# A mixture-of-experts kernel with attention: two experts' slots of a late batch scattered ahead, and the tile table, tile 0's cast and batch 3's ranks in another order

## Chip, cores and metric

The kernel runs on one core of a Trainium2 chip. The metric is device microseconds of one launch. The kernel before has a median of 884.2 us over three runs (883.07, 884.2 and 886.65).

## What is computed

There are 4 batches of 512 tokens with 512 values each, and a context of 128 values a token. A first layer adds to x an adjacency made from x and from the context; a second adds a mixture of 16 experts with 4 chosen a token.

```
sim   = mean over 4 heads of Q K^T, with Q, K from ctx          # 512 x 512 for each batch
A     = sigmoid(sim) where sim is among the largest 153 of its row, else 0
x     = x + (1 - g) * layernorm(x) + g * (A + A^T) / 2          # g = sigmoid(gamma_raw)
t     = layernorm(x)                                            # 2048 tokens
top   = 4 largest of t @ router^T + router_bias ; score = softmax(top)
for each expert e: gate, up = even and odd columns of t @ gate_up[e] + its bias, limited at 7
                   out += score * ((up + 1) * gate * sigmoid(1.702 * gate) @ down[e] + its bias)
x     = x + out
```

## The kernel before

The five engines (TensorE or PE, VectorE or DVE, ScalarE or ACT, GpSimd or POOL, and SyncE or SP, which only issues DMAs) each run a list of instructions written out by hand, and meet on semaphores. Each engine takes its own list in order, so the order in the code is the order of the work. SP's transfers share one hardware queue, ScalarE has another, and GpSimd issues the indirect transfers, one for 128 rows.

**The head, about 0 to 200 us.** For batches 0 to 3 the kernel computes scores, finds the rows' thresholds by a search, forms x, normalises it, and routes. The last part of a batch in DVE's list (L1152 to 1220) takes the router's logits, the four best experts of each token (`best_i`, `ek`), their one-hot rows `hot`, running counts `before`, and from TensorE's `rank` (L751) the position of each token in its expert, `posk`. `slot_i` is the row of the table `slot_rows` in HBM in which the token's number and score go: expert e owns the rows from 2048 e on. `payload` holds number and score. POOL writes them with 16 indirect scatters a batch (`scatter`, L388 to 396; each 128 rows of 8 bytes). Rows nobody writes hold a pad token whose row of x is zero. `norm` (ACT, L545) makes the normalised rows, which SP stores in `xn_rows` (L322).

**The loop over tiles, from about 196 us.** A tile is 128 consecutive slots of one expert. Each needs its slot rows (`gslot` for the gather, `aslot` for the adding store), a gather of 128 rows of `xn_rows` into `xg` (POOL, `gather`, L423), then on TensorE four transposes (`tr_x`), on ACT a rounded copy `xh` (`high_x`), on DVE the rest `xl` (`low_x`), 24 products of gate and up in two halves of 12 (`gate_up`, L859), DVE's `gate` (L1041) and ACT's sigmoid giving `hb`, four transposes (`tr_h`), `hh` and `hl`, 12 products of `down`, ACT's scaling by the score into `yb`, and POOL's adding store into the output (`add`, L432). Step T on TensorE is: first half of tile T, `tr_h` of T-1, `tr_x` of T+1, second half of T, `down` of T-1 (L872 to 892). POOL's step T gathers tile T+3 and adds T-1.

**Which tile is what.** Tiles 0 to 3 (`FROZEN`) are the first 512 slots of expert 0, and are closed after batch 2: what batch 3 sends to expert 0 goes behind them. So they run before batch 3's slots are known, and their slot loads wait for the 48 scatters of batches 0 to 2 (L317). From tile 4 on a table that DVE makes from the counts (L1223 to 1267, `table_words`) says for each tile its expert, its slots, and when the next expert's weights are split into high and low parts. SP loads the words to `tile_tab` (L334); its slot loads for tiles 4 to 6 (L341) wait for the table and for all 64 scatters. ACT loads the slots from tile 7 on (L610). A weight chunk is 768 KB of an expert's four; the next expert's are loaded (`load_half`, L294) into one raw buffer, each when the one before has landed and DVE has freed its place.

**The stretch that the change touches** (185 to 250 us) in the lists of before: POOL ends batch 2's scatters, gathers tiles 0 to 3 (L447), does batch 3's 16 scatters (L449), then gathers 4 to 6 and adds 0 to 2 in turn. TensorE: `rank(EARLY)`, `tr_x(0, 0)`, step 0 (L894 to 897). ACT: `norm(3)`, exponentials, `high_x(0, 0)` (L601, 686). DVE: batch 3's routing with `low_x(0, 0)` behind `payload` (L1204), the counts, `low_x(1, 1)`, four bias additions, three table instructions, `gate(0, 0, 0)` (L1240), then the remaining 19 table instructions (L1269).

Of the kernel before, what the change touches and what calls it, by code (L numbers as in the profile page):

```python
# [30 lines left out]
TILES = -(-(TOKENS * TOP_K // P + E - 1 + FROZEN) // UNROLL) * UNROLL  # L31
SLOTS = E * TOKENS
GU = 2 * D
# [18 lines left out]
def xattn_moe_kernel(nc, x, ctx_in, wq, wk, gamma_raw, rw, rb, gup, gupb, dwn, dwnb, out):  # L52
# [18 lines left out]
    with ctx:  # L71
# [36 lines left out]
        payload = sb("payload", [P, NT * TOP_K, 2], u32)  # L108

# [122 lines left out]
        for name in ("const_in", "ctx_in_s", "ctx_rest_in", "pad_out", "pool_c", "dve_c", "rsum_ps", "zeroed", "bd_in", "bd_high", "bd_split", "dense_high", "dense_split", "wT_ps", "wT_done", "gam_done",  # L232
# [4 lines left out]
                     "payload_done", "scat", "chain", "words_done", "cnt_read", "table_in", "table_done", "guess_done", "counted", "moved", "ok_done", "ok_ps",  # L237
# [35 lines left out]
        def _(sp):  # L273
# [20 lines left out]
            def load_half(e, h, bias_at, trio=0, j=0):  # L294
# [4 lines left out]
                for c in range(HALF * h, HALF * (h + 1)):  # L299
                    if c % HALF:  # L300
                        if not isinstance(e, int):
                            sp.wait_ge(done, 3 * RAW[h] * trio + at)
                        elif e:
                            sp.wait_ge(done, at)
# [9 lines left out]
            for b in range(NB):  # L314
                rows = slice(b * N, (b + 1) * N)
                if b == EARLY:
                    sp.wait_ge(S["scat"], 16 * RT * TOP_K * EARLY)  # L317
# [13 lines left out]
            load_half(1, 1, 1)  # L331
# [4 lines left out]
            sp.wait_ge(S["scat"], 16 * RT * TOP_K * NB)  # L336
# [5 lines left out]

            for e in range(2, min(4, E)):
# [12 lines left out]
        def _(pool):  # L356
# [31 lines left out]
            def scatter(batches, count):  # L388
                for k in range(scattered[0], min(scattered[0] + count, batches * RT * TOP_K)):
                    if k == 0:  # L390
                        pool.wait_ge(S["pad_out"], 48)
                    if k % (RT * TOP_K) == 0:
                        pool.wait_ge(S["payload_done"], k // (RT * TOP_K) + 1)
                    pool.indirect_dma_start(slot_d, bass.IndirectOffsetOnAxis(slot_i[:, k:k + 1], 0),  # L394
                                            payload[:, k, :], None).then_inc(S["scat"], 16)
                    scattered[0] += 1

# [21 lines left out]
            scatter(EARLY, NT * TOP_K)  # L419
# [29 lines left out]
            scatter(NB, NT * TOP_K)  # L449
            pool.wait_ge(S["xn2_out"], 16 * NB)  # L450
            pool.wait_ge(S["acc_out"], 16 * NB)
            for T in range(1, FROZEN):
                gather(T + 3, (T + 3) % UNROLL)
                add(T - 1, T - 1)
# [17 lines left out]
        def _(act):  # L472
# [117 lines left out]
            for b in range(NB):  # L590
# [10 lines left out]
                norm(b)  # L601
# [57 lines left out]
            def step(T, k):  # L659

                offs = 0
                if not known(T, FROZEN):
                    own, offs = word(act, 0, T), word(act, 1, T)
                    load_slots(field(act, offs, "slots_3"), (k + 3) % UNROLL, gslot, gslot_in)
# [20 lines left out]

            exponentials(EARLY)
            high_x(0, 0)
# [14 lines left out]
        def _(pe):  # L702
# [190 lines left out]

            rank(EARLY)  # L894
            tr_x(0, 0)
# [412 lines left out]
```

## Time and profile before

| | |
|---|---|
| median of three runs | 884.2 us |
| the profiled execution itself | 887.75 us |
| its span, first to last instruction | 885.9 us |
| mean granted TensorE clock | 0.904 of full |
| busy: TensorE, VectorE, ScalarE, GpSimd | 773.9, 595.6, 402.9, 313.2 us |
| tiles run (gate additions) | 72 |
| indirect scatters of slots | 64, 65.2 us on GpSimd |

Busy times are the sums of an engine's instructions and say nothing of who waited. In a timeline an idle time in brackets stands ahead of an instruction with the one that ended it. A pair "4.33 x6" is the time from the first start to the last end of six like instructions. TensorE's weight loads (PEld) lie beside its products.

### The profile page before, as it was taken

The page shows a single profiled execution, that of the slowest core. Times are in us where ns is not written, and L with a number is a line of the kernel's source. Part 1 is how long each engine was busy: PE and PEld are TensorE (multiplying, and loading weights), DVE is VectorE, ACT ScalarE, POOL GpSimd, SP SyncE. Part 2 cuts the span into 40 slices and gives each one's busy share as a digit, 9 for nine tenths or more (in the row PEclk, how much of TensorE's full clock was granted, in tenths as well). Part 3 has the DMA queues.
Part 4 walks back from the last instruction along what each step waited for, and adds up shares of the span by engine and source line. Part 5 has one row for each costly group of instructions (what it writes and reads, how often), then busy time and mean ns, then how long its engine had stood idle before and what let it go on. Part 6 is the DMA issues. An engine that isn't in the chain of part 4 may idle for free.

```text
span 885.9 us, 16747 instructions
## 1 busy us (share of the span) xinstructions
PE 773.9 (87%) x3566; PEld 625.9 (71%) x3567; DVE 595.6 (67%) x1068; ACT 402.9 (45%) x663; POOL 313.2 (35%) x352
## 2 busy tenths in 40 slices
PE   5464647369999999999999999999999999999993
PEld 2134336357788888788888878878788878888882
DVE  3679789796657557667575767766766586775541
ACT  2998797641425225425253342543452254352221
POOL 1330656766333323233232323323333224232231
PEclk9765565558999999999999999999999999999997
DMA  8501121246674634575546647467646453823231
GB/s 282 205 0 43 54 36 61 49 125 198 155 178 103 169 61 107 171 208 126 157 107 169 180 92 227 112 178 209 181 123 189 72 172 80 226 51 63 54 59 31
DMA packets 70706, 112.06 MB, mean 126 GB/s; under 512 B 29894, under 2 KB 32198, under 8 KB 70598
## 3 DMA queue, kind: packets, MB, share of 16 engines
q1 hardware_dynamic: 32454, 74.22, 24.9%
q0 software_dynamic: 18416, 36.53, 21.2%
q10 hardware_dynamic: 19728, 0.15, 1.2%
q8 instruction: 34, 0.56, 0.3%
q14 instruction: 74, 0.61, 0.2%
HBM read 84.05 MB, written 28.90 MB: 127 GB/s over the span
## 4 chain that ended last, share of the span: by engine, by line
PE 72%; ACT 11%; issue 5%; POOL 5%; DVE 2%; DMA 2%; ACTq 1%; DVEq 1%; SPq 0%; POOLq 0%
PE gate_up_ps L853 40%; PE bank L853 22%; PE bank L835 3%; PE bank L843 3%; ACT marks L519 3%; POOL slot_rows L394 3%; ACT bgu L519 3%; PE bank L737 1%; ACT x_sb L532 1%; PE gate_up_ps L742 1%; ACT A L529 1%; DMA xg<-xn_rows,gslot 1%; ACT xn L550 1%; ACT w L656 1%; ACT L529 1%
## 5 line engine op out<-in xcount | busy, mean ns | idle before, releaser
L853 PE MATMUL gate_up_ps<-w,xh 128*128 (+1 forms) x1152 | 363.7, 397 | 1.5 <-DVE xl L1033 1.5
L853 PEld LDWEIGHTS gate_up_ps<-w,xh 128*128 128x128 f32 x1152 | 212.0, 189 | 42.6 <-issue 1.9
L438 POOL DMA_INDIRECT out_dram<-yb,aslot x72 | 133.9, 1859 | 280.5 <-ACT yb L637 240.7
L853 PE MATMUL gate_up_ps<-w,xl 128*128 (+1 forms) x576 | 226.2, 393 | 0.0
L853 PE MATMUL bank<-w,hh 128*128 (+1 forms) x576 | 180.6, 395 | 7.5 <-DVE hl L1038 6.6
L630 ACT ACTIVATE sg<-gc 128x512 f32<-128x512 f32 x72 | 45.6, 634 | 219.7 <-DVE gc L1048 219.7
L429 POOL DMA_INDIRECT xg<-xn_rows,gslot x75 | 76.0, 1014 | 177.8 <-DMA gslot<-slot_rows 157.4
L1044 DVE TENSOR_TENSOR gu<-gate_up_ps,bgu 128x1024 f32<-128x1024 f32 x72 | 88.1, 1224 | 68.3 <-PE gate_up_ps L853 68.1
L853 PEld LDWEIGHTS bank<-w,hh 128*128 128x128 f32 x576 | 107.9, 189 | 36.0 <-issue 14.3
L1038 DVE TENSOR_TENSOR hl<-bank,hh 128x512 fp32r<-128x512 f32 x72 | 49.6, 688 | 117.4 <-ACT hh L624 117.4
L853 PEld LDWEIGHTS gate_up_ps<-w,xl 128*128 128x128 f32 x576 | 108.7, 189 | 23.6
L624 ACT CAST hh<-bank 128x512 fp32r<-128x512 f32 x72 | 42.2, 587 | 160.1 <-PE bank L843 158.9
L1075 DVE TENSOR_TENSOR w<-raw_w,w 128x1536 f32 x56 | 96.0, 1755 | 26.2 <-issue 17.3
L853 PE MATMUL bank<-w,hl 128*128 (+1 forms) x288 | 112.7, 391 | 0.0
L656 ACT CAST w<-raw_w 128x1536 f32 x56 | 79.9, 1474 | 6.9 <-issue 5.9
L394 POOL DMA_INDIRECT slot_rows<-payload,slot_i x64 | 65.2, 1019 | 20.6 <-issue 19.0
L853 PEld LDWEIGHTS bank<-w,hl 128*128 128x128 f32 x288 | 54.5, 189 | 11.2
L637 ACT ACTIVATE yb<-bank,aslot 128x512 f32<-128x512 f32 x72 | 49.6, 689 | 24.2 <-PE bank L853 18.6
L1033 DVE TENSOR_TENSOR xl<-bank,xh 128x512 fp32r<-128x512 f32 x73 | 49.7, 681 | 4.9 <-ACT xh L617 4.9
L1052 DVE SCALAR_TENSOR_TENSOR h<-uc,gc 128x512 f32<-128x512 f32 x72 | 49.9, 693 | 2.7 <-DVE uc L1049 0.2
L1058 DVE TENSOR_TENSOR hb<-h,sg 128x512 f32<-128x512 f32 x72 | 49.9, 692 | 2.7
L835 PE MATMUL bank<-ident,xg 128*128 128x128 f32 x292 | 44.4, 275 | 1.4 <-DMA xg<-xn_rows,gslot 1.4
(209 smaller groups left out, 802.7 us busy)
## 6 DMA issues: line engine op xcount, KB each, us to landing
raw_w<-_L_ffn_gate_up_proj_dram SPq DMA_DIRECT2D x64, 512.0 KB, 4.5
raw_w<-in_L_ffn_down_proj_dram SPq DMA_DIRECT2D x64, 256.0 KB, 5.7
bgu<-n_gate_up_proj_bias_dram SPq DMA_DIRECT2D x16, 512.0 KB
x_sb<-in_x_dram SPq DMA_DIRECT2D x4, 1024.0 KB, 11.6
xn_rows<-xn SPq DMA_DIRECT2D x4, 1024.0 KB, 5.9
out_dram<-x_sb SPq DMA_DIRECT2D x4, 1024.0 KB, 6.1
xg<-xn_rows,gslot POOLq DMA_INDIRECT x75, 3.8
out_dram<-yb,aslot POOLq DMA_INDIRECT x72, 4.9
```

Of the source, the lines that this page charges most:

```text
L394: pool.indirect_dma_start(slot_d, bass.IndirectOffsetOnAxis(slot_i[:, k:k + 1], 0), payload[:, k, :], None).then_inc(S["scat"], 16)
L429: pool.indirect_dma_start(xg[:, k, :], None, xn_d, bass.IndirectOffsetOnAxis(gslot[:, k, 0:1], 0)).then_inc(gathered[k], 16)
L438: pool.indirect_dma_start(out_v, bass.IndirectOffsetOnAxis(aslot[:, k, 0:1], 0), yb[:, k % 2, :], None, bounds_check=TOKENS - 1, oob_is_er ...
L519: nc.scalar.activation(marks[b % 2][:, r, :], sim[:, b % 2, r, :], ACT.Sign, bias=nguess[:, b % 2, r:r + 1], accum_out=signs[:, b % 2, r:r ...
L656: nc.scalar.copy(w[:, bass.ds(buf, 1), 0, c, :].rearrange("p a d -> p (a d)"), raw_w[:, c, :]).then_inc(S["hi_done"], 1)
L835: last = T_(ps_x[:, c * P:(c + 1) * P], xg[:, k, c * P:(c + 1) * P], ident[:])
L853: last = nc.tensor.matmul(out_ps, lhs[:, rows], w[:, bass.ds(buf, 1), part, c, cols].rearrange("p a d -> p (a d)"), start=(m == 0), stop=( ...
L1033: V.tensor_tensor(xl[:, k % 2, :], ps_x[:], xh[:, k % 2, :].bitcast(fp32), ALU.subtract).then_inc(S["xl_done"], 1)
L1044: V.tensor_tensor(gu[:], psG[k % 2][:], bgu[:, bass.ds(bias, 1), :].rearrange("p a d -> p (a d)"), ALU.add).then_inc(S["gu_read"], 1)
L1052: V.scalar_tensor_tensor(out=h1[:], in0=uc[:], scalar=1.0, in1=gc[:], op0=ALU.add, op1=ALU.mult).then_inc(S["gated"], 1)
L1058: V.tensor_tensor(hb[:, k % 2, :], h1[:], sg[:], ALU.mult).then_inc(S["h_done"], 1)
L1075: V.tensor_tensor(w[:, bass.ds(buf, 1), 1, c, :].rearrange("p a d -> p (a d)"), raw_w[:, c, :], w[:, bass.ds(buf, 1), 0, c, :].rearrange(" ...
```

## The change

Three things are altered together.

1. For batch 2 the slots of expert 0, and for batch 3 those of experts 0 and 1, are scattered by extra transfers of their own: one for each 128 tokens and expert, 4 and 8 in all. A token that did not choose the expert gets a row number beyond the table (`FAR`), and the transfer has a bounds check that leaves such rows out. The regular 16 scatters of these batches have the same check and leave out what the extra ones wrote. The loads of tiles 0 to 3's slots then wait for the four (`first_2`), the loads for tiles 4 to 6 for the eight (`first_3`), and only ACT's load for tile 8 waits for all. The table is built so that expert 1 has at least four tiles, hence tiles 4 to 7 belong to expert 0 or 1.
2. DVE makes all of the table ahead of tile 0's gate. SP issues the next expert's fourth weight chunk after the table and the three slot loads rather than before them.
3. `tr_x(0)` comes ahead of batch 3's ranks on TensorE, `high_x(0)` ahead of the exponentials and these ahead of `norm(3)` on ACT, and `low_x(0)` ahead of the one-hot rows on DVE. POOL spreads the remaining scatters of batches 2 and 3 between the gathers and the adds of the first tiles.

```diff
-TILES = -(-(TOKENS * TOP_K // P + E - 1 + FROZEN) // UNROLL) * UNROLL
+SECOND = 4
+TILES = -(-(TOKENS * TOP_K // P + E - 1 + FROZEN + SECOND - 1) // UNROLL) * UNROLL
+FAR = float(1 << 20)
...
@@ SyncE
                 if b == EARLY:
-                    sp.wait_ge(S["scat"], 16 * RT * TOP_K * EARLY)
+                    sp.wait_ge(S["scat"], 16 * RT * TOP_K * (EARLY - 1))
+                    sp.wait_ge(S["first_2"], 16 * RT)
...
             sp.wait_ge(S["lo_done"], HC)
-            load_half(1, 1, 1)
+            load_half(1, 1, 1, only=0)
             sp.wait_ge(S["words_done"], 1)
...
-            sp.wait_ge(S["scat"], 16 * RT * TOP_K * NB)
+            sp.wait_ge(S["first_3"], 16 * RT * 2)
             for T in range(1, UNROLL):
...
+            load_half(1, 1, 1, only=1)
@@ GpSimd
+                    within = {} if k < RT * TOP_K * (EARLY - 1) else dict(bounds_check=SLOTS - 1, oob_is_err=False)
                     pool.indirect_dma_start(slot_d, bass.IndirectOffsetOnAxis(slot_i[:, k:k + 1], 0),
-                                            payload[:, k, :], None).then_inc(S["scat"], 16)
+                                            payload[:, k, :], None, **within).then_inc(S["scat"], 16)
...
+            def scatter_first(ready, rows, done):
+                pool.wait_ge(S["first_done"], ready)
+                for i in rows:
+                    for r in range(RT):
+                        pool.indirect_dma_start(slot_d, bass.IndirectOffsetOnAxis(first_i[:, i, r:r + 1], 0),
+                                                first_pay[:, i, r, :], None, bounds_check=SLOTS - 1,
+                                                oob_is_err=False).then_inc(S[done], 16)
...
-            scatter(EARLY, NT * TOP_K)
+            scatter_first(1, (0,), "first_2")
+            scatter(EARLY, 6)
...
             for T in range(FROZEN):
                 gather(T, T)
-            scatter(NB, NT * TOP_K)
+            scatter(EARLY, 5)
+            scatter_first(2, (1, 2), "first_3")
+            scatter(EARLY, NT * TOP_K)
+            scatter(NB, 2)
             pool.wait_ge(S["xn2_out"], 16 * NB)
+            gather(FROZEN, 0)
             pool.wait_ge(S["acc_out"], 16 * NB)
-            for T in range(1, FROZEN):
-                gather(T + 3, (T + 3) % UNROLL)
-                add(T - 1, T - 1)
+            add(0, 0)
+            scatter(NB, 5)
+            gather(FROZEN + 1, 1)
+            scatter(NB, 4)
+            add(1, 1)
+            scatter(NB, 5)
+            gather(FROZEN + 2, 2)
+            add(2, 2)
@@ ScalarE
-                norm(b)
+                if b < EARLY:
+                    norm(b)
...
+                    if isinstance(T, int) and T == FROZEN + 1:
+                        act.wait_ge(S["scat"], 16 * NT * TOP_K)
                     load_slots(field(act, offs, "slots_3"), (k + 3) % UNROLL, gslot, gslot_in)
...
+            high_x(0, 0)
             exponentials(EARLY)
-            high_x(0, 0)
+            norm(EARLY)
             routed(EARLY)
@@ TensorE
+            tr_x(0, 0)
             rank(EARLY)
-            tr_x(0, 0)
@@ VectorE
+                if b == EARLY:
+                    low_x(0, 0)
                 link(V.tensor_copy(ek[:], best_i[:, :, 0:TOP_K]))
+                ahead = max(0, b + 2 - EARLY)
+                at = slice(0, 1) if b < EARLY else slice(1, 3)
+                if ahead:
+                    send(V.tensor_scalar(skip[:], ek[:].rearrange("p r k -> p (r k)"), ahead - 0.5, FAR, ALU.is_lt, ALU.mult))
...
+                if ahead:
+                    link(V.tensor_tensor(first_v[:, :, :, 0:ahead], hot[:, :, :, 0:ahead],
+                                         score[:].unsqueeze(3).broadcast_to([P, RT, TOP_K, ahead]), ALU.mult))
+                    send(V.tensor_reduce(first_pay[:, at, :, 1].bitcast(fp32).rearrange("p e r -> p r e"),
+                                         first_v[:, :, :, 0:ahead].rearrange("p r k e -> p r e k"), AX.X, ALU.add))
                 dve.wait_ge(S["rank_ps"], b + 1)
...
+                if ahead:
+                    send(V.scalar_tensor_tensor(out=first_pos[:, :, 0:ahead], in0=onehot[:, :, 0:ahead], scalar=-FAR,
+                                                in1=pos[:, :, 0:ahead], op0=ALU.mult, op1=ALU.add))
...
+                if ahead:
+                    V.tensor_scalar(first_i[:, at, :].rearrange("p e r -> p r e"), first_pos[:, :, 0:ahead], FAR, None,
+                                    ALU.add).then_inc(S["first_done"], 1)
...
-                link(V.tensor_copy(slot_i[:, sl], posk[:].rearrange("p r k -> p (r k)")))
+                if ahead:
+                    link(V.tensor_tensor(slot_i[:, sl], posk[:].rearrange("p r k -> p (r k)"), skip[:], ALU.add))
...
-                if b == EARLY:
-                    low_x(0, 0)
...
+            link(V.tensor_scalar(til[:, 1:2], til[:, 1:2], float(SECOND), None, ALU.max))
...
-            gate(0, 0, 0)
...
             table_words()
+            gate(0, 0, 0)
             step(1, 1)
```

`load_half` gets an argument `only` that issues one of its two chunks. The four scratch tensors `first_i`, `first_pay`, `first_pos` and `first_v`, and `skip`, are small and new.

## Rows read from the trace of the kernel before

**Rows 1.** the page's first part: engine, busy us, share of the span, instructions
```profile
PE 773.9 (87%) x3566; PEld 625.9 (71%) x3567; DVE 595.6 (67%) x1068; ACT 402.9 (45%) x663; POOL 313.2 (35%) x352
...
```

**Rows 2.** the chain of waits, 120 to 330 us: start, us, what
```profile
...
192.16 3.83 DMA xg<-xn_rows,gslot
...
198.64 5.33 PE gate_up_ps L853 x12
...
233.78 2.76 PE gate_up_ps L853 x12
...
```

**Rows 3.** TensorE's timeline: start, us, instruction, count [idle before, releaser]
```profile
...
194.43 0.61 PE L754 MATMUL gate_up_ps<-before,ones 128*128 128x16 f32 x2 [6.07 <-DVE before L1182]
...
196.03 1.12 PE L835 MATMUL bank<-ident,xg 128*128 128x128 f32 x4
...
212.98 0.66 PE L843 MATMUL bank<-ident,hb 128*128 128x128 f32 x4 [0.97 <-DVE hb L1058]
...
233.12 0.66 PE L835 MATMUL bank<-ident,xg 128*128 128x128 f32 x4 [1.35 <-DMA xg<-xn_rows,gslot]
...
251.82 0.60 PE L835 MATMUL bank<-ident,xg 128*128 128x128 f32 x4
...
```

**Rows 4.** GpSimd's timeline, 80 to 330 us
```profile
...
165.88 0.96 POOL L394 DMA_INDIRECT slot_rows<-payload,slot_i  x1 [0.47 <-DVE payload L1202]
167.15 0.95 POOL L394 DMA_INDIRECT slot_rows<-payload,slot_i  x1 [0.30 <-issue]
...
197.91 1.00 POOL L394 DMA_INDIRECT slot_rows<-payload,slot_i  x1 [1.01 <-DVE payload L1202]
...
229.75 0.98 POOL L429 DMA_INDIRECT xg<-xn_rows,gslot  x1 [11.67 <-ACT yb L637]
...
```

**Rows 5.** scatters (L394) and adding stores (L438) by source: ns min/median/max
```profile
...
L394 POOL DMA_INDIRECT slot_rows<-payload,slot_i x64: 954/958/2080, 103.6 to 217.1; - x64
...
L438 POOL DMA_INDIRECT out_dram<-yb,aslot x72: 1564/1584/3127, 231.0 to 876.1; - x72
...
```

**Rows 6.** SyncE's timeline of DMA issues, 80 to 330 us
```profile
...
179.71 0.38 SPq L328 DMA_DIRECT2D out_dram<-x_sb  x1
...
210.00 0.67 SPq L306 DMA_DIRECT2D raw_w<-in_L_ffn_down_proj_dram  x1
...
221.35 1.80 SPq L334 DMA_DIRECT2D tile_tab<-words  x2
227.15 3.40 SPq L341 DMA_DIRECT2D gslot<-slot_rows  x3
...
```

**Rows 7.** VectorE's timeline, 205 to 300 us
```profile
...
205.90 0.69 DVE L1033 TENSOR_TENSOR xl<-bank,xh 128x512 fp32r<-128x512 f32 x1 [4.69 <-ACT xh L617]
...
209.47 1.22 DVE L1044 TENSOR_TENSOR gu<-gate_up_ps,bgu 128x1024 f32<-128x1024 f32 x1
...
212.85 0.18 DVE L1243 TENSOR_TENSOR hotv<-hotv,turns 128x32 f32<-128x32 f32 x1
...
215.38 0.13 DVE L1267 TENSOR_SCALAR laps_tab<-total_i 1x1 int32<-1x1 int32 x1
...
```

**Rows 8.** SyncE's waits, 195 to 235 us: total us, times, longest
```profile
...
SPq L305 <- DMA raw_w<-in_L_ffn_down_proj_dram: 9.8, 1, 9.8
...
SPq L254 <- DMA tile_tab<-words: 2.7, 1, 2.7
...
```

**Rows 9.** ScalarE's timeline, 110 to 290 us
```profile
...
271.41 2.85 ACT L656 CAST w<-raw_w 128x1536 f32 x2 [0.17 <-issue]
...
```

**Rows 10.** granted clock by stretch: us, busy us by engine, PEclk, DMA, GB/s
```profile
...
65.00:66.00 1.00, 0.46 (x5) 0.22 (x3) 1.00 (x2) 1.00 (x3) 0.30 (x2) 1.00 0.00 0
...
67.00:68.00 1.00, 0.00 (x0) 0.00 (x0) 1.00 (x3) 1.00 (x5) 0.00 (x0) 0.88 0.02 8
...
204.00:205.00 1.00, 1.00 (x9) 0.85 (x7) 0.00 (x0) 0.26 (x1) 0.73 (x1) 0.85 0.31 96
...
231.00:234.00 3.00, 1.65 (x12) 1.27 (x11) 3.00 (x2) 1.80 (x3) 2.97 (x1) 1.00 0.32 88
...
```

More of the change, by code:

```diff
@@ L108, in xattn_moe_kernel @@
         payload = sb("payload", [P, NT * TOP_K, 2], u32)
+        first_i = sb("first_i", [P, 3, RT], u32)
+        first_pay = sb("first_pay", [P, 3, RT, 2], u32)
+        first_pos = sb("first_pos", [P, RT, 2])
+        first_v = sb("first_v", [P, RT, TOP_K, 2])
+        skip = sb("skip", [P, RT * TOP_K])
         at = -(-nc.sbuf_base // 64) * 64
@@ L236, in xattn_moe_kernel @@
                      "rank_ps", "dense_done", "scT_ps", "scT_done", "bd_ps", "bo_done", "acc_out", "slots_done",
-                     "payload_done", "scat", "chain", "words_done", "cnt_read", "table_in", "table_done", "guess_done", "counted", "moved", "ok_done", "ok_ps",
+                     "payload_done", "scat", "first_done", "first_2", "first_3", "chain", "words_done", "cnt_read", "table_in", "table_done", "guess_done", "counted", "moved", "ok_done", "ok_ps",
                      "raw_in0", "raw_in1", "hi_done", "lo_done", "xT_ps", "xh_done", "xl_done", "gu_ps", "gu_read", "gc_done", "sg_done",
@@ L292, in _, with load_half @@
                          zero_rows.unsqueeze(1).broadcast_to([P, RT, H])).then_inc(S["pad_out"], 16)
-            def load_half(e, h, bias_at, trio=0, j=0):
+            def load_half(e, h, bias_at, trio=0, j=0, only=None):
                 gate_up, down, bias = (gup_v[e], dwn_v[e], gupb[e:e + 1, :]) if isinstance(e, int) else (
@@ L299, in load_half @@
                 for c in range(HALF * h, HALF * (h + 1)):
+                    if only is not None and c % HALF != only:
+                        at += 32
+                        continue
                     if c % HALF:
@@ L939, in _ @@
                           token_id[:].bitcast(u32).unsqueeze(2).broadcast_to([P, NT, TOP_K])).then_inc(S["dve_c"], 1)
+            for i, b in enumerate((EARLY - 1, EARLY, EARLY)):
+                V.tensor_copy(first_pay[:, i, :, 0], token_id[:, RT * b:RT * (b + 1)].bitcast(u32)).then_inc(S["dve_c"], 1)
             dve.wait_ge(S["wT_ps"], 1)
@@ L1194, in _ @@
                                      slot0_e[:].unsqueeze(1).broadcast_to([P, RT, E]), ALU.add))
+                if ahead:
+                    send(V.scalar_tensor_tensor(out=first_pos[:, :, 0:ahead], in0=onehot[:, :, 0:ahead], scalar=-FAR,
+                                                in1=pos[:, :, 0:ahead], op0=ALU.mult, op1=ALU.add))
                 link(V.tensor_tensor(hotv[:], hot[:], pos[:].unsqueeze(2).broadcast_to([P, RT, TOP_K, E]), ALU.mult))
+                if ahead:
+                    V.tensor_scalar(first_i[:, at, :].rearrange("p e r -> p r e"), first_pos[:, :, 0:ahead], FAR, None,
+                                    ALU.add).then_inc(S["first_done"], 1)
                 link(V.tensor_reduce(posk[:], hotv[:], AX.X, ALU.add))
                 sl = slice(b * RT * TOP_K, (b + 1) * RT * TOP_K)
-                link(V.tensor_copy(slot_i[:, sl], posk[:].rearrange("p r k -> p (r k)")))
+                if ahead:
+                    link(V.tensor_tensor(slot_i[:, sl], posk[:].rearrange("p r k -> p (r k)"), skip[:], ALU.add))
+                else:
+                    link(V.tensor_copy(slot_i[:, sl], posk[:].rearrange("p r k -> p (r k)")))
                 if b == EARLY - 1:
@@ L1238, in _ @@
             link(V.tensor_tensor(held, past, room[:].unsqueeze(1).broadcast_to([P, 5, E]), ALU.mult))
-            send(V.tensor_reduce(block_at[:], held, AX.X, ALU.add))
-            gate(0, 0, 0)
+            link(V.tensor_reduce(block_at[:], held, AX.X, ALU.add))
             def table_words():
```

## The prediction

> **What bounds the kernel now.** I read the busy shares first: TensorE (PE) works 87% of the span, more than any other engine [rows 1]. Then the chain of waits. From tile 4 to the end it is expert products, so a change in the head pays only by as much as it moves the expert loop forward. In the head [rows 2] the chain runs through GpSimd's (POOL's) scatters of batch 2, tile 0's gather (3.83 us), tile 0's products, and batch 3's scatters; the reader is to see that the first 12 products of tile 0 take 5.33 us and a later dozen 2.76. TensorE's timeline [rows 3] then shows where it stands still: 6.07 us until batch 3's one-hot counts, 0.97 us at 212.98 for tile 0's `hb`, and 1.35 us at 233.12 for tile 4's gathered rows. Those, the slow first dozen, and the string 196.03 to 198.64 (transposes of tile 0, cast, remainder, products) are all there is to win: no wait in the loop behind them is touched.
>
> **The change, step by step**, against the profiled execution (887.75 us, span 885.9; it ran 3.5 us above the median of 884.2, and I apply the sum to the median).
>
> *Tile 0's rows.* Four scatters replace sixteen before its slots are read. They stand 1.26 us apart (0.958 of work and 0.30 of idle [rows 4, 5]), so from 165.88 POOL is through with them at 170.9 and with six more at 178.5. But SyncE (SP) first has to issue batch 2's output store, which waits for VectorE (DVE) until 179.71 [rows 6]. So the slot load goes out at about 180.6 and the gather follows as at tile 4 (227.15 to 229.75, 2.6 us [rows 4, 6]): 183.2, plus 3.83 is 187.0. TensorE ends batch 3's router products at 188.4 (6.07 before 194.43). The rows are there, by 1.4 us, and the transposes, the cast and the wait for rows fall out of the path.
>
> *Extra DVE instructions.* Batch 2 gains five small ones (`skip`, `first_v`, `first_pay`, `first_pos`, `first_i`), batch 3 the same. A row like them is the table: 19 instructions from 212.85 to 215.51, 0.14 us each [rows 7]. Four or five in batch 2 stand on DVE's chain: 0.5 us (0.3 to 0.7). In batch 3 `low_x(0)` (0.6) and `skip` (0.1) come ahead of the counts. The ranks on TensorE so start 1.2 us later, at 195.6 instead of 194.43. They take 1.6 us to 196.03, and the products follow at once: 197.2 instead of 198.64. **Gain 1.4 us** (1.2 to 1.6). ScalarE's `norm(EARLY)` now comes after the exponentials: done near 196 instead of 192.6, which delays only SP's store of batch 3's rows, not needed before tile 4's gather.
>
> *The table ahead of the gate.* From `low_x(1)` on everything hangs on tile 0's first dozen, hence 205.90 becomes 204.5. The gate, at 209.47, could start at 208.1; the table's 2.66 us and one `link` (0.1) put it to 210.8. From gate to TensorE's transposes of `hb` are 3.51 us (209.47 to 212.98), so these start at 214.3: **loss 1.3 us** against 212.98. TensorE's stall there grows from 0.97 to 3.7 us. What hid the table before, DVE waiting for nothing after `hb`, no longer does. Bounds: 0.9 to 1.8, by the bounds of the extra instructions and 0.3 for the engines' queues.
>
> *Tile 4's rows.* Now the table goes out at 210.8. The load of the next expert's fourth weight chunk moves from 220.5 to behind the slot loads, 222 to 227; its split stands behind tile 3's second dozen, at 233.78, and still finds it. SP needs 5.8 us from first table load to first slot load (221.35 to 227.15) and 2.6 to the gather: 219.2. POOL must have done the eight first scatters of experts 0 and 1 (from 198.1: before, the first scatter came 1.9 us after the ranks' end at 196.03 [rows 4], and `first_i` comes ahead of four instructions of that string, so I take 0.9 after 197.2; at 1.9 POOL is still in time), five of batch 2 and two of batch 3: 15 x 1.26 = 18.9, 217.0. So the gather goes at 219.2, lands at 223.0, and TensorE asks at 231.77 + 1.3 = 233.1. **The 1.35 us stall goes**; tile 4 stands where it stood (1.3 - 1.35 = -0.05).
>
> The table loads stand on SP's queue behind two weight loads issued at 210.00, which landed 9.8 us after their issue ended [rows 6, 8]; before, the table had only the next chunk ahead of it. If they queue, the chunk, 1.4 us earlier, is there at 219.1; the table's landing to the first slot load took 1.3 (223.15 plus a wait of 2.7, to 227.15), and with 2.6 the gather comes at 223.0. I keep both, 219.2 and 223.0. The Trainium skill (DMA: Bandwidth & Descriptors, "Two DMAs through the same engine are not ordered") says that within one queue of one DMA engine transfers start in order; by it the sum is the 223.0, without it the 219.2.
>
> *Tiles 5 and 6.* Fourteen scatters of batch 3 now sit between POOL's gathers and adds. From gather 4 to gather 6: two gathers 2.6, two adds 3.8 (1.58 and 0.30 each), 14 x 1.26 = 17.6, together 24.0, then 3.8 to land. With 219.2 that is 247.0 (some 248 if add 0 waits for tile 0's result, a step behind the 214.3), with 223.0 it is 250.8, and 1.5 more if the first add takes 3.1, the longest in the trace [rows 5]. Tile 6's transposes came at 251.82 [rows 3]. Slack 4 to -0.5 us: I take 0.3 of new stall. ScalarE's new wait for all scatters, in step 5, has high and low parts of tile 4's `h` queued behind it, which TensorE's down product needs; the last scatter ends with the last of the fourteen, by 247 to 251, about when that step starts, so the wait costs nothing while this holds.
>
> *Second expert at least four tiles.* The third expert's first half is split at 271.41 [rows 9], in step 7, whose tile follows the one transposed at 251.82. That place is the second tile of an expert, and only of one with four or more (three splits late in its first, fewer split both halves). So expert 1 begins with tile 6 and has four anyway: no tile is added.
>
> Sum: -1.4 + 2.7 - 1.35 + 0.3, about **+0.3 us**: 884.5. A measurement of this kernel can tell about 0.5% (4.4 us) from no change.
>
> **The rivals.**
> *The clock falls in the longer stall.* With nothing to do from 65.5, TensorE was still at 2.4 GHz until about 67.8 and then at 1.2 [rows 10]; here it is empty for 3.7 us. Tile 0 began at 198.64 and the clock rose at about 204.3: 5.7 us at half rate, worth up to 2.8 us. For it: the longer idle. Against: the stall of 1.35 us at tile 4 left the clock at full rate, and at 3.7 us between dense products the trace has no case. The time would be 885.7 to 887.3. The Trainium skill (TensorE: Matmul & The Clock Gate, "Part 1: The HAM clock gate") calls the throttled rate the default that activity releases, which speaks for this rival; the row at 67.8 agrees.
> *A scatter with a bounds check is dearer (the other side).* Of 44 such none is in the trace. The plain scatter has 0.958 us; the only indirect transfer with a bound, the adding store, has 1.584 [rows 5], but it also adds and moves 256 KB. So a scatter changes by something between -0.96 (if one with all its rows out of bounds cost only the 0.30 around it; that gains the 0.3 of stall and no more, POOL being in time) and +0.63. I take the plain 0.958, since size and form are the plain one's. At +0.6 POOL is ready for gather 4 at 198.1 + 15 x 1.86 = 226.0 and tile 6's rows land at 226.0 + 27.8 + 8.4 = 262.2: 10.4 late, 894.9. Every 0.1 costs 2.9 us once the slack is gone; +0.4 makes 4.6 us, so from there it decides. Place: tile 6's transposes.
> *The clock rises sooner.* The ranks now run straight into the products from 195.6. If the rise follows the start of dense work it comes at 201.3 or earlier, during the first dozen: 1 to 2 us less, and all of it carries to the gate, since DVE waits for that dozen: 882 to 883.
> *It doesn't do what it says:* a tile floor that adds up to three tiles, four with rounding, at three dozens of 2.76 and two sets of transposes, some 9 us each, would be 36 us. The row at 271.41 speaks against it.
>
> **How the numbers follow.** Forecast 0.52 (882.5 to 886.5); clock falls 0.18; dearer scatters 0.22 (889 to 897); clock rises sooner 0.07; extra tiles 0.01. Slower by over 0.5%: 0.22 + 0.01 and 0.01 from the clock's upper end beside a late gather, 0.24. Faster: no case's own time reaches it; 0.04 for the sooner clock with runs that come out low, as runs shown spread over 3.6 us. Same: 0.72. Range 881.5 to 894.5: it takes in the scatters up to +0.6 nearly whole.
>
> **What would show it.** Right: tile 0's transposes near 189, its first product near 197; `hb`'s transposes later than 212.98 with a stall of 3 to 4 us before; no stall at tile 4's transposes; tile 6's within a microsecond of before; scatters still 1.26 apart. Wrong: a bounded scatter of 1.3 us or more and tile 6's rows late; a granted clock of 0.50 after 212; more than 72 gates; or a first product after 199.

## The result and the profile after

The changed kernel takes 896.25 us, the kernel before in the same rounds 885.42: ratio 1.0125, 95% interval 1.0096 to 1.0155. That is slower by 10.8 us, where +0.3 was forecast and 894.5 was the upper end of the range. The profiled execution has 900.59 us and a span of 898.6, which is 12.7 above the span of before.

The page's first part shows that hardly any engine has more to do than in [rows 1]: VectorE 0.9 us, and POOL 14.5 us, mostly its 12 extra scatters.

```profile
span 898.6 us, 16817 instructions
...
PE 770.7 (86%) x3566; PEld 625.0 (70%) x3567; DVE 596.5 (66%) x1082; ACT 402.9 (45%) x663; POOL 327.7 (36%) x364
```

TensorE's timeline of the changed kernel answers to [rows 3] (start, us, engine, line, operation, then in brackets the idle time before it and its releaser):

```profile
188.80 1.11 PE L870 MATMUL bank<-ident,xg 128*128 128x128 f32 x4 [3.87 <-DMA xg<-xn_rows,gslot]
193.46 0.61 PE L789 MATMUL gate_up_ps<-before,ones 128*128 128x16 f32 x2 [3.54 <-DVE before L1225]
...
210.77 0.66 PE L878 MATMUL bank<-ident,hb 128*128 128x128 f32 x4 [3.48 <-DVE hb L1095]
...
232.31 0.66 PE L870 MATMUL bank<-ident,xg 128*128 128x128 f32 x4 [1.16 <-DMA xg<-xn_rows,gslot]
...
245.14 0.66 PE L870 MATMUL bank<-ident,xg 128*128 128x128 f32 x4 [3.53 <-DMA xg<-xn_rows,gslot]
...
262.31 1.12 PE L870 MATMUL bank<-ident,xg 128*128 128x128 f32 x4 [6.28 <-DMA xg<-xn_rows,gslot]
```

The reader is to see the last row. SP's store of batch 2's rows, ahead of all that was changed, is issued at 160.03 here and at 162.33 before, so this execution's head is 2.3 us earlier; "aligned" below means 2.3 added to a time of this trace. Tile 4's transposes (232.31, aligned 234.6) are 1.5 us later than before; tile 6's, 251.82 before, come at 262.31, aligned 264.6, 12.8 us late. What follows them takes 2.2 us more than before, and with the earlier head this makes the 12.7 us of the span. Tiles 4, 5 and 6 each wait for their gathered rows, and each wait is longer than the one before.

POOL's timeline says why the rows are late (answers to [rows 4]):

```profile
197.40 0.98 POOL L415 DMA_INDIRECT slot_rows<-first_pay,first_i  x1 [0.30 <-issue]
...
206.41 0.98 POOL L415 DMA_INDIRECT slot_rows<-first_pay,first_i  x1 [0.30 <-issue]
...
215.74 0.98 POOL L407 DMA_INDIRECT slot_rows<-payload,slot_i  x1 [0.30 <-issue]
228.84 0.98 POOL L451 DMA_INDIRECT xg<-xn_rows,gslot  x1 [12.12 <-ACT yb L669]
...
240.46 0.99 POOL L451 DMA_INDIRECT xg<-xn_rows,gslot  x1 [0.30 <-issue]
...
256.50 0.99 POOL L451 DMA_INDIRECT xg<-xn_rows,gslot  x1 [0.30 <-issue]
```

POOL is ready for gather 4 at 216.7 and stands still until 228.84. The releaser named, `yb`, is of an instruction long done; what it waits for is the slot load, as SP's timeline [rows 6] and SP's waits [rows 8] show:

```profile
205.53 0.43 SPq L339 DMA_DIRECT2D out_dram<-x_sb  x1
206.00 0.50 SPq L315 DMA_DIRECT2D raw_w<-_L_ffn_gate_up_proj_dram  x1
206.55 1.40 SPq L316 DMA_DIRECT2D raw_w<-in_L_ffn_down_proj_dram  x1
207.99 2.75 SPq L345 DMA_DIRECT2D tile_tab<-words  x2
226.33 3.40 SPq L352 DMA_DIRECT2D gslot<-slot_rows  x3
```

```profile
SPq L350 <- DMA slot_rows<-first_pay,first_i: 8.9, 1, 8.9
...
SPq L261 <- DMA tile_tab<-words: 5.5, 1, 5.5
```

As the traces stand, the table load is issued 13.4 us sooner than before (221.35), the slot load only 0.8 sooner (227.15): 18.3 us lie between the two, where before it was 5.8. SP first waited 5.5 us for the table, 2.7 before, and then 8.9 us for the eight first scatters to land, which had left POOL at 207.4. The twelve extra scatters land 3.5 to 13.2 us after their issue. The windows (us, busy us by engine, then granted clock, DMA share, GB/s) show DMA engines that are busy and move little:

```profile
204.00:208.00 4.00, 3.28 (x15) 2.39 (x13) 3.65 (x24) 0.00 (x0) 3.08 (x4) 1.00 0.46 26
208.00:212.00 4.00, 1.23 (x10) 1.19 (x11) 2.61 (x5) 1.17 (x3) 3.08 (x4) 1.00 0.58 52
212.00:216.00 4.00, 4.00 (x12) 3.13 (x11) 1.29 (x2) 0.54 (x2) 3.09 (x4) 0.57 1.12 314
...
260.00:264.00 4.00, 1.70 (x6) 1.58 (x7) 0.69 (x1) 1.13 (x2) 0.71 (x1) 0.50 0.68 172
```

26 and 52 GB/s at half the engines' time, against 314 right behind. In the trace's single transfers, the 67 pieces of 4096 bytes that begin between 206 and 212, where the weight loads run, take 0.7 to 1.6 us in the mean of each 2 us and up to 5.0; the median elsewhere is 0.16. The same rows show the clock: it fell behind the stall ahead of `hb` (0.57) and again at tile 6 (0.50).

### The profile page after: what moved, and what is told of

Read it like the earlier page. It is cut to its first block, busy times and chain, and to the rows that moved or that the text cites. A ratio compares the mean times of both kernels' runs of the same rounds, so it can differ in the third digit from the quotient of the medians.

```text
span 898.6 us, 16817 instructions
## 1 busy us (share of the span) xinstructions
PE 770.7 (86%) x3566; PEld 625.0 (70%) x3567; DVE 596.5 (66%) x1082; ACT 402.9 (45%) x663; POOL 327.7 (36%) x364
## 4 chain that ended last, share of the span: by engine, by line
PE 61%; issue 2%; DMA 2%; DVE 2%; ACT 1%; DVEq 1%; ACTq 1%; POOL 0%; POOLq 0%
PE gate_up_ps L888 36%; PE bank L888 20%; PE bank L870 3%; PE bank L878 3%; DMA out_dram<-yb,aslot 2%; DMA xg<-xn_rows,gslot 1%; ACT w L688 1%; DVE hl L1075 1%; DVE w L1112 1%; DVE gu L1081 0%; DVEq L1107 0%; DVEq L261 0%; DVE h L1089 0%; ACTq L642 0%; ACTq L261 0%
## 5 line engine op out<-in xcount | busy, mean ns | idle before, releaser
L888 PEld LDWEIGHTS gate_up_ps<-w,xh 128*128 128x128 f32 x1152 | 214.3, 191 | 41.1
L1075 DVE TENSOR_TENSOR hl<-bank,hh 128x512 fp32r<-128x512 f32 x72 | 49.6, 689 | 123.4 <-ACT hh L656 123.4
L407 POOL DMA_INDIRECT slot_rows<-payload,slot_i x64 | 68.0, 1062 | 19.7 <-issue 19.3
L669 ACT ACTIVATE yb<-bank,aslot 128x512 f32<-128x512 f32 x72 | 49.6, 690 | 25.2 <-PE bank L888 18.3
```

Source lines behind the costliest of these rows:

```text
L888: last = nc.tensor.matmul(out_ps, lhs[:, rows], w[:, bass.ds(buf, 1), part, c, cols].rearrange("p a d -> p (a d)"), start=(m == 0), stop=( ...
L1075: V.tensor_tensor(hl[:, k % 2, :], ps_h[:], hh[:, k % 2, :].bitcast(fp32), ALU.subtract).then_inc(S["hl_done"], 1)
```

## The experiments

Each stands against the kernel before in its own rounds. The three columns behind the ratio say how long after batch 3's ranks the transposes of tiles 4, 5 and 6 begin, from each TensorE timeline, so that differences of the head drop out. An edit marked "in short" is not the code word for word.

| run | median us | ratio to before, 95% | tile 4 | tile 5 | tile 6 |
|---|---|---|---|---|---|
| before | | 1 | 38.7 | 47.8 | 57.4 |
| changed | 896.25 | 1.0125 (1.0096 to 1.0155) | 38.9 | 51.7 | 68.9 |
| 1 spare rows | 895.81 | 1.0151 (1.0116 to 1.0186) | 39.1 | 51.5 | 65.0 |
| 2 table ahead of the chunk | 892.10 | 1.0111 (1.0080 to 1.0141) | 37.5 | 49.7 | 63.6 |
| 3 gate ahead of the table | 895.59 | 1.0132 (1.0103 to 1.0161) | 39.3 | 50.0 | 66.9 |
| 4 scatters ahead of gather 4 | 896.69 | 1.0159 (1.0133 to 1.0184) | 48.6 | 59.6 | 69.2 |
| 5 idle time filled | 884.55 | 1.0009 (0.9982 to 1.0035) | 37.6 | 46.8 | 57.2 |
| 6 the same, gate first | 884.89 | 1.0019 (0.9994 to 1.0045) | 38.6 | 49.6 | 59.2 |
| 7 batch 2 alone | 891.00 | 1.0079 (1.0055 to 1.0104) | 41.9 | 53.0 | 62.6 |
| 8 first rows dropped | 892.48 (one run) | | 36.0 | 45.2 | 61.8 |
| 9 slots spread | 888.79 | 1.0046 (1.0018 to 1.0073) | 37.7 | 47.0 | 60.1 |
| 10 spread, gate, order | 883.83 | 0.9993 (0.9973 to 1.0013) | 33.8 | 43.2 | 56.8 |
| 11 and the table ahead | 885.07 | 1.0009 (0.9992 to 1.0026) | 33.9 | 43.2 | 56.8 |
| 12 as 11, not spread | 890.89 | 1.0079 (1.0053 to 1.0106) | 35.0 | 46.8 | 61.8 |
| 13 as 11, last four later | 879.43 | 0.9945 (0.9923 to 0.9967) | 33.9 | 43.2 | 52.8 |
| 14 kernel before, spread | 882.14 | 0.9972 (0.9950 to 0.9993) | 38.1 | 47.4 | 56.9 |

**1. Spare rows instead of skipped ones.** Rows that are not chosen get an index of their own behind the table, and no scatter has a bound (in short):

```
-first_i = first_pos + FAR          # out of bounds where not chosen
+first_i = chosen ? position : a spare row of the table
-indirect_dma_start(..., bounds_check=SLOTS - 1, oob_is_err=False)
+indirect_dma_start(..., None)
```

> Slots of tokens that an extra transfer must not write go to spare rows of their own behind the table, and no transfer has a bounds check; DVE gets six or seven more small instructions, under 1 us. In the changed kernel's trace a skipped row stands as a 4-byte transfer. Theory A (14 scatters queued on GpSimd behind a late gather of tile 4, the late gather coming from SyncE's table load standing behind weight chunks): nothing of that is touched, 894 to 899 us. Theory B (the skipped rows' 4-byte transfers clog the DMA engines from 206 to 223 us, and everything else follows): the stretch flows, table lands near 214 us, 884 to 888 us.

895.81. Tile 4's and 5's waits stay (1.68 and 3.14), with no skipped row left: skipped rows are not what holds up the transfers. Here they have become writes, but run 8, which skips more of them, has no hold-up.

**2. The table and slot loads ahead of both weight chunks** (in short)

```
 sp.wait_ge(S["lo_done"], HC)
-load_half(1, 1, 1, only=0)
 ... table and slot loads ...
-load_half(1, 1, 1, only=1)
+load_half(1, 1, 1)
```

> SyncE issues the table's loads and the slot loads ahead of both of the last two weight chunks of the next expert, not between them. Theory A: the table no longer stands behind 768 KB, its slots' gather goes up to 8 us earlier than 228.8, tiles 5 and 6 wait correspondingly less: 887 to 891 us. Theory B: the queue is stuck by the scatters in any case and the chunk before the table still stands ahead of it; 893 to 898 us.

892.1, a median 4 us below the changed kernel's, but the ratios to the kernel before, 1.0111 and 1.0125, can't be told apart; what the edit does is read from the trace. The slot load goes at 222.09 instead of 226.33 and tile 4's stall is gone, but SP now waits 9.5 us for the first scatters to land. So one queue's order is part of tile 4's wait and not the whole.

**3. The gate ahead of the table**

```
-table_words()
 gate(0, 0, 0)
+table_words()
```

> The table is again made after tile 0's gate. Theory A: the 3.5 us stall before the transposes of tile 0's hb goes and with it the fall of the clock at 212.6 us; but tile 6's rows come when GpSimd has done its 14 scatters, which start no earlier, so at most 1 us of gain: 894 to 898 us. Theory C (the clock fall in the longer stall makes the loss): 888 to 891 us.

895.59. The stall ahead of `hb` is 1.08 instead of 3.48, and the clock stays up; but tile 4 then waits 5.62 and tile 6 7.13. What is gained at the gate is handed back at the rows.

**4. All of batch 3's scatters ahead of gather 4**, in the order of the kernel before (in short):

```
-scatter(NB, 2); gather 4; add 0; scatter(NB, 5); gather 5; scatter(NB, 4); add 1; scatter(NB, 5); gather 6
+scatter(NB, 16); gather 4; add 0; gather 5; add 1; gather 6
```

> GpSimd does all of batch 3's scatters before tile 4's gather, where it sat idle for 12 us, and then gathers and adds in turn as before. Theory A: tiles 5 and 6 find their rows, the stalls of 3.5 and 6.3 us there go, what stays is the table stall and the clock fall against an earlier start: 884 to 888 us. Theories B and C: the stalls there are only part of it, 890 us or more.

896.69. Gather 4 goes at 235.32 and tile 4 stalls 10.91; tiles 5 and 6 don't stall. Before or between the gathers, the scatters cost the same: POOL has 34 of them between gather 3 and gather 6, 16 in the kernel before.

**5. The idle time filled**, on top of run 2 (in short):

```
-scatter(NB, 2); gather 4; add 0; scatter(NB, 5); gather 5; scatter(NB, 4); add 1; scatter(NB, 5); gather 6
+scatter(NB, 8); gather 4; add 0; scatter(NB, 3); gather 5;                 add 1; scatter(NB, 5); gather 6
```

> The changed kernel with the table and slot loads ahead of both last weight chunks on SP, and eight instead of two of batch 3's scatters on POOL ahead of gather 4 (then 3 and 5 in place of 5, 4 and 5). Theory A' (the loss is POOL's 34 scatters between gathers 3 and 6 plus the 12 us in which it stands idle for tile 4's late slot load): the six scatters moved, 7.7 us, fill the 8.6 us that POOL still waited with the table ahead alone; gather 4 stays at 224 to 226, gather 6 goes some 6 us earlier than with the table ahead alone, tile 5's and tile 6's stalls (2.7 and 3.2) vanish, and the time is 885 to 888. Rival C (the stalls at tiles 5 and 6 come from landings and ScalarE's wait for all scatters, not from POOL's order): 891 to 893, as with the table ahead alone.

884.55, half a microsecond below what theory A' said: six scatters put where POOL stood still, and tile 6 goes from 63.6 to 57.2.

**6. The gate first as well** (the edits of runs 2, 3 and 5)

> The run before with tile 0's gate ahead of the table as well. A': with POOL's slack restored the gate's 2.4 us are kept this time and the clock does not fall in that stall; the table then goes out 1.2 us later, so gather 4 goes at about 226 and tile 4, asked for some 3 us sooner, may stall 1 to 3 us. 881 to 886. Rival C: as the run before, 889 to 893.

884.89: in A''s range, but no gain on run 5. The stall ahead of `hb` is 1.08, and tile 4 takes it back: gather 4 goes at 222.31, beside the weight chunks just issued, and lands 7.3 us later (`229.62`, stall 4.93).

**7. Batch 2's first scatters alone**: no `first_3`, no floor of four tiles, SP's list as before, the gate first.

```
-ahead = max(0, b + 2 - EARLY)
+ahead = int(b == EARLY - 1)
...
-scatter_first(2, (1, 2), "first_3")
...
-sp.wait_ge(S["first_3"], 16 * RT * 2)
+sp.wait_ge(S["scat"], 16 * RT * TOP_K * NB)
```

> Batch 2's four first scatters and tile 0's new order alone: batch 3 has no first scatters, no floor of four tiles, SP's loads and their wait for all scatters as in the kernel before, the gate ahead of the table. 26 scatters stand ahead of gather 4 (16 in the kernel before), but they begin some 7 us sooner. A': the last scatter ends at 224, the slot load follows at 226, gather 4 at 228 to 229; tile 4 asks at about 230 and stalls 2 to 4 us; tiles 5 and 6 have no scatters between them and no stall. 882 to 886, that is the earlier tile 0 is lost again at tile 4 but nothing beyond it. Rival C: 889 or more, if the later experts lose for another reason that stays in this version (the added vector instructions, ScalarE's later norm). It also shows whether the weight packets stall at 206 to 212 without the first scatters of batch 3.

891.0, above A''s 882 to 886. The 26 scatters end at 226.6, where 224 was worked out, but the table, issued at 220.80, and the scatters land only by 231.09, and gather 4 goes at 233.68 instead of 228. Of these 5.7 us 2.6 are the scatters' later end, and most of the rest is their landing: the slot load follows 4.5 us behind the last of them, where 2 had been taken. So A' alone did not give the size. Weight pieces were held up here too, without batch 3's first scatters: those that begin at 206 to 210 take 2.2 to 2.6 us in the mean.

**8. Batch 3's first rows dropped**: all rows of its eight first scatters are out of bounds and write nothing.

```
-V.tensor_scalar(first_i..., first_pos..., FAR, None, ALU.add)
+V.tensor_scalar(first_i..., first_pos..., FAR * (1 + int(b == EARLY)), None, ALU.add)
```

> The changed kernel with every row of batch 3's eight first scatters out of bounds, so that they write nothing (tiles 4 and up lack those tokens). If the writes of the chosen rows, which lie side by side in one expert's slots, hold up the weight packets of 206 to 212 us, the packets take 0.16 us as elsewhere, the table lands within 6 us of its issue (213 to 215) and gather 4 goes at 217 to 220. If the stall belongs to the loads and SP's queue whatever the scatters write, the table still lands near 225 and gather 4 goes at 227 to 229.

The 4096-byte pieces of 206 to 212 take 0.16 to 0.19 us in the mean and 0.55 at most, the twelve extra scatters land within 3.1 to 3.7 us, and the slot load goes at 217.08, gather 4 at 220.69. SP's timeline and the windows of this run:

```profile
207.41 3.07 SPq L345 DMA_DIRECT2D tile_tab<-words  x2
217.08 3.39 SPq L352 DMA_DIRECT2D gslot<-slot_rows  x3
```

```profile
204.00:208.00 4.00, 3.39 (x15) 2.46 (x14) 3.66 (x24) 0.00 (x0) 3.08 (x4) 1.00 0.71 219
208.00:212.00 4.00, 1.14 (x9) 1.13 (x10) 2.71 (x5) 1.07 (x2) 3.09 (x4) 1.00 1.02 365
```

219 and 365 GB/s where the changed kernel had 26 and 52, with POOL's list, the bounded transfers and SP's list unchanged: the written rows hold up the loads. Tile 6 still stalls 6.87, for want of POOL's time.

**9. The slots spread.** A chosen row goes to the next free slot of its expert, so the writes lie side by side, 8 bytes apart. Here neighbours lie 2 KB apart; three more vector instructions a batch:

```
-pos = ps_rank + slot0_e
+pos_i = ps_rank + slot0_e
+pos = 257 * pos_i - 32895 * (pos_i >> 7)      # slot s in row 257*(s % 128) + s // 128
-sp.dma_start(gslot[:, k, :], slot_d[k * P:(k + 1) * P, :])
+sp.dma_start(gslot[:, k, :], slot_d.rearrange("(p a) t -> a p t", p=P)[k])
```

> The changed kernel with a slot table in which slot s lies in row 257*(s%128) + s//128, so that neighbouring slots of one expert lie 2 KB apart and no longer 8 bytes; three more vector instructions in each batch (about 0.4 us each on VectorE's chain). Theory B' (the stall of the weight packets comes from 8-byte writes to neighbouring places, since it went when those rows were dropped): the packets of 206 to 212 take below 0.7 us each, the table lands by 215, gather 4 goes at 219 to 222, tile 4 doesn't stall; tile 6 still stalls 5 to 8 us for want of POOL time, as with the rows dropped: 891 to 894. Rival D (any 8-byte writes beside the loads do it, wherever they lie): packets of 2 to 5 us again, gather 4 at 228 or later, 895 to 899.

888.79, 7.5 us less than the changed kernel and below what B' allowed. SP's timeline and the windows:

```profile
205.88 1.68 SPq L347 DMA_DIRECT2D tile_tab<-words  x2
213.88 3.37 SPq L354 DMA_DIRECT2D gslot<-slot_rows  x3
```

```profile
204.00:208.00 4.00, 1.82 (x9) 1.17 (x7) 3.72 (x19) 0.47 (x1) 3.01 (x4) 1.00 0.92 317
208.00:212.00 4.00, 2.55 (x13) 2.28 (x14) 2.60 (x4) 1.24 (x3) 3.08 (x4) 0.86 0.85 296
```

Every row is written, and yet nothing is held up (no 4096-byte piece of 204 to 212 above 0.85 us): it is the neighbouring places and not the writes as such. Rival D falls. Tile 6 still waits 3.40.

**10, 11, 12. Spread, gate first, and a new order on POOL**: 4 scatters ahead of gather 4, then 2, add 0, 2, gather 5, 4, add 1, 4, gather 6. Run 10 has the table between the weight chunks, run 11 ahead of both, run 12 is run 11 without the spread slots.

```
# in short
+scatter(NB, 4); gather 4; scatter(NB, 2); add 0; scatter(NB, 2); gather 5; scatter(NB, 4); add 1; scatter(NB, 4); gather 6
```

> The run before with the gate ahead of the table, and POOL's 16 scatters of batch 3 set 4 ahead of gather 4, 2 ahead of add 0, 2 ahead of gather 5, 4 ahead of add 1, 4 ahead of gather 6. The table stays between the two last weight chunks. B' with A': gather 4 at 218 to 221, gather 6 at 241 to 244, stalls at tiles 4 to 6 below 2 us in all: 879 to 884. Rival D: the table lands at 225, gather 4 at 228, tile 4 stalls 4 to 6 us: 886 to 890.

> The run before with the table and slot loads ahead of both weight chunks. B' with A': gather 4 at 217 to 220, ahead of the two chunks' loads; tile 4's stall 0 to 2 us, tile 6 below 1.5: 878 to 883. Rival D: as the run with filled idle time and the gate first, 883 to 886, with a slot load at 217 to 222 and a landing of 5 to 7 us.

> The run before with the slot table laid out as in the changed kernel: what the order alone gives. Against the run with filled idle time and the gate first, gather 4 goes four scatters (5 us) sooner if its slots are there (217.4 plus 2.6 in that run: 220), and add 0 and add 1 find work ahead of them instead of waiting. A' without B': tile 4's stall 2 to 4 us instead of 4.9, 881 to 885. If B' holds, this one is 1 to 4 us slower than the run before it; if D holds, they are alike.

Run 10's 883.83 is within what was expected, run 11's 885.07 is 2 us above it and run 12's 890.89 6 us. In run 12 POOL stood idle for 3.9 us ahead of gather 4 and had 12 scatters between it and gather 6, where run 6 had 8. Runs 11 and 12 differ by the layout alone: 5.8 us. With it, tiles 4 and 5 don't stall in runs 10 and 11; what is left is tile 6 (4.02 and 3.91), and POOL is never idle ahead of its gather (242.04 in run 11).

**13. The last four scatters behind gather 6**, and ScalarE's wait for all scatters behind its `high_x(6)`, on top of run 11:

```
 add(1, 1)
-scatter(NB, 4)
 gather(FROZEN + 2, 2)
+scatter(NB, 4)
 add(2, 2)
```

> The version with spread slots, gate first and the table ahead of both chunks, with the last four scatters of batch 3 behind gather 6 instead of ahead of it, and ScalarE's wait for all scatters (with tile 8's slot load) moved behind its high part of tile 6 in step 5. A' (what is left, 3.9 us at tile 6, is POOL's queue of scatters ahead of gather 6): gather 6 goes 5 us sooner, at about 237, tile 6 doesn't stall; tile 8's slots come some 5 us later, at about 250, and are still in time: 879 to 883. Rival E (the stall only moves on, to ScalarE's wait or to tile 8): 884 to 886.

879.43, against both kernels faster: ratio to the kernel before 0.9945 (0.9923 to 0.9967). Against run 14, the kernel before with the same layout in the same rounds, it is 2.7 us. TensorE's timeline has one wait above 0.25 us left between the ranks and 290 us, and gather 6 goes at 235.99 (TensorE, then SP, then POOL):

```profile
190.11 0.61 PE L793 MATMUL gate_up_ps<-before,ones 128*128 128x16 f32 x2 [3.54 <-DVE before L1229]
...
205.33 0.66 PE L882 MATMUL bank<-ident,hb 128*128 128x128 f32 x4 [1.09 <-DVE hb L1099]
...
236.85 0.72 PE L892 MATMUL bank<-w,hh 128*128 x2 [0.22 <-issue]
```

```profile
207.68 1.46 SPq L346 DMA_DIRECT2D tile_tab<-words  x2
211.59 3.38 SPq L353 DMA_DIRECT2D gslot<-slot_rows  x3
```

```profile
216.78 0.99 POOL L452 DMA_INDIRECT xg<-xn_rows,gslot  x1 [0.31 <-issue]
...
235.99 1.00 POOL L452 DMA_INDIRECT xg<-xn_rows,gslot  x1 [0.30 <-issue]
```

Rival E falls; the stall at tile 6 was POOL's queue.

**14. The kernel before with spread slots, and nothing else**

> The kernel before with the spread slot table and nothing else. Its weight packets stalled 2 us at 208 and at 220 too. B': they take below 0.7 us, the table's wait of 2.7 and tile 4's stall of 1.35 us shrink to nothing or stay at POOL's time; the three added vector instructions a batch cost 0.3 to 1 us ahead of tile 0: 882.5 to 885, within 0.2% of before. If the layout were worth the 7 us that it gave the changed kernel, whatever else is in it: 877 to 880.

882.14, ratio 0.9972 (0.9950 to 0.9993): a little below what B' said. Its slot load goes 5.1 us after the table, and gather 4 at 219.66 (before 229.75) finds its place with time to spare:

```profile
212.07 1.80 SPq L336 DMA_DIRECT2D tile_tab<-words  x2
217.16 3.38 SPq L343 DMA_DIRECT2D gslot<-slot_rows  x3
```

The 4096-byte pieces of 208 to 222 take 0.65 at most, as expected, and tile 4's stall of 1.35 us is gone. The kernel before had the hold-up too; its POOL had slack enough that in this stretch only this stall showed of it. But tile 6 comes only 0.5 us sooner after the ranks than before, so the 2.5 us of the medians are for the most part not won there. A further part is in the head: from SP's store of batch 1's output to that of batch 2's rows pass 15.3 us, and 15.1 to 15.6 in the other four traces with spread slots, against 17.1 to 17.2 in the kernel before and in all ten other traces with neighbouring slots. TensorE's granted clock in the first 5 us of it is 0.84 here and 0.50 in the kernel before. Whether that comes of the layout or of the three more instructions no run here separates; the medians of runs 9 to 11 and 13 can hold it too, the three columns of the table don't.

## Why the prediction was wrong, point by point

- **Tile 0's rows: half right.** The slot load went out at 178.25, aligned 180.6, as forecast, but gather 0 began only at 183.98, aligned 186.3, where 183.2 was forecast: the 2.6 us in between had been taken from tile 4's place. The transposes at 188.80 had waited 3.87 us for it, which the sum had put out of the path. It cost 0.27 us, as long as DVE waited for ACT's `xh` ahead of `low_x(0)`; the ranks waited for DVE after them in any case (3.54).
- **Extra DVE instructions: right.** The ranks began at 193.46, aligned 195.8; forecast 195.6.
- **The table ahead of the gate: right.** `hb`'s stall is 3.48, forecast 3.7; run 3 shows that the order of the two is its cause (1.08).
- **The clock's two rivals: both came true.** The clock rose within the first dozen, at about 198.6, 5 us after the ranks began (a pair of products took 1.05 us until then and 0.63 after), so DVE got to the table at 204.83, aligned 207.1, where 208.1 was forecast, 1.0 won; behind the stall the clock fell to 1.2 GHz for part of 212 to 216 (0.57 granted; four trios of products from 211.62 took 4.41 us instead of 2.72: 1.7 lost). It fell behind tile 5's stall too (0.57 in 246 to 250), which tile 6's wait covers. At tile 6 it fell once more (0.50 in 260 to 264), and from its transposes to the end it takes 636.3 us instead of 634.1: 2.2 more, which no rival had. The rule that the Trainium skill states (TensorE: Matmul & The Clock Gate, "Part 1: The HAM clock gate"), the throttled rate as the default, agrees with these rows: behind these three waits the products ran at the lower of the two rates.
- **Tile 4's rows: here it failed.** "So the gather goes at 219.2", or 223.0 if the transfers queue; it went at 228.84, aligned 231.1. POOL was ready at 216.7, aligned 219.0, where 217.0 was forecast, and still in time for the 219.2; the issue of the table was right (aligned 210.3, forecast 210.8). The step took SP's 5.8 us from table to slot load from the kernel before, where POOL was through with its scatters 3.3 us ahead of the table; now eight scatters into neighbouring slots ran beside two weight loads and a store. Measured: 18.3 us; 9.7 with those rows dropped, 8.0 with the slots spread. And 8.9 of the 18.3 was the wait for these scatters to land, for which the sum had no term: it counted them as done when POOL had issued them. A range whose upper end was queueing behind one chunk could not hold it: no row of the kernel before was read for how long a weight load takes beside scatters, though SP had waited 9.8 us for one and 2.7 for the table [rows 8], and run 14, where the two are 5.2 and 0.4, shows that this was the same hold-up.
- **Tiles 5 and 6: the term that was too small.** Forecast 24.0 us from gather 4 to gather 6 and 3.8 to land; it was 27.7 and 5.8, since several of the 14 scatters took 1.3 to 2.4 us beside other transfers. From 247.0 the lateness of gather 4 (11.9), the longer string (3.7) and the longer landing (2.0) give 264.6, which is tile 6's time. The slack of 4 to -0.5 us was named; that it was all the cover the late table had was not.
- **Bounded scatters: the dear ones did not come.** By source, min/median/max in ns:

```profile
L407 POOL DMA_INDIRECT slot_rows<-payload,slot_i x64: 954/983/2440, 101.4 to 255.2; - x64
```

```profile
L415 POOLq MOVE  x12: 29/29/29, 162.7 to 199.8; - x12
L415 POOL DMA_INDIRECT slot_rows<-first_pay,first_i x12: 982/983/1432, 163.6 to 206.4; - x12
...
DMA to landing us min/median/max: 3.5/4.9/13.2
```

  0.98 against 0.96 [rows 5]. The rival on the slower side had the right place, tile 6's transposes, and the wrong price: the scatters cost not by their length but by their number and by what they do to other transfers. That its 894.9 lies near the measured 896.25 is luck.
- **ScalarE's wait for all scatters: not free.** It held ScalarE for 6.7 us, when tile 6 was late anyway; run 13 moved it at no loss. **Extra tiles: none**, as forecast (72 gates).

Of the 1.25%, then, spreading the slots alone gives back 0.8 (run 9, 1.0046; the head's part is in it), and filling POOL's idle time with the table ahead 1.2 (run 5, 1.0009): they overlap, because either one restores part of the same slack.
## What to carry to other kernels

Count what a serial engine has to do between two points where others wait for it: adding 12 scatters and moving 10 others later took no engine near its limit on average, and yet put 34 between two gathers where 16 had been. A load's landing time is not its own: when a change moves it beside other transfers, look first at what these do to the loads that are there already. A write that others wait for is done when it has landed, not when it is issued. And an order is worth trying again once the thing that made it late is gone: the change with spread slots, POOL's list in the order in which it is asked, and the gate ahead of the table as in the kernel before is 0.55% faster than that kernel, and 0.3% faster than that kernel with spread slots.

## What was not expected of the hardware

- Indirect writes of 8 bytes to neighbouring rows of HBM slowed weight loads beside them from 0.16 us a 4096-byte piece to 0.7 to 1.6 in the mean, and up to 5.0; 2 KB apart they didn't (0.85 at most). In the kernel before, the pieces that begin at 208 to 210 and 220 to 222 take 1.8 and 1.6 us in the mean. Not every load beside such writes is slow: there the 112 pieces of 210 to 212, while POOL goes on scattering, take 0.16.
- A skipped row of a bounded scatter still counts in the trace, with 4 bytes instead of 8: its transfers of eight rows have 64 bytes when all are written and 32 when none is, and a scatter of all rows skipped takes POOL the same 0.98 us.
- TensorE's clock rose 5 us after the ranks began, when products followed them without a gap, and fell behind both stalls of 3.5 us (`hb`'s and tile 5's), but not behind one of 1.2 (tile 4's).
